# Two heads' query projections beside the first layer norm of a Perceiver layer

**Trace summary.** How to read it: one execution, slowest core, us unless ns; L and a number is a source line. 1 busy time by engine, 2 the same in 40 slices (tenths; PEclk the granted TensorE clock), 3 DMA queues, 4 the chain that set the end, 5 groups by cost and what they waited for, 6 DMA issues and landing times.

```text
span 2550.3 us, 39459 instructions
## 1 busy us (share of the span) xinstructions
PE 2435.4 (95%) x15153; PEld 1171.9 (46%) x15153; DVE 1528.9 (60%) x1897; ACT 1031.1 (40%) x1389; POOL 848.5 (33%) x465
## 2 busy tenths in 40 slices
PE   6999998599999989979999999999998999999999
PEld 2333333355555544435554445555443444444444
DVE  5666667677777721157766666776115446666654
ACT  4212212466666621134335555654113343443422
POOL 4777777466766500020008604553002000000000
PEclk9999999799999999989999999999999999999999
DMA  4111111455555441101113212655112211222721
GB/s 145 36 53 35 52 61 61 120 120 115 115 117 119 99 129 50 50 26 48 54 39 60 58 41 66 128 121 116 58 50 99 83 34 64 77 92 92 262 84 58
DMA packets 293644, 209.56 MB, mean 82 GB/s; under 512 B 241840, under 2 KB 260272, under 8 KB 293296
## 3 DMA queue, kind: packets, MB, share of 16 engines
q1 hardware_dynamic: 275568, 204.91, 29.0%
q0 software_dynamic: 1088, 2.16, 0.5%
q10 hardware_dynamic: 16896, 1.18, 0.4%
HBM read 139.92 MB, written 17.96 MB: 62 GB/s over the span
## 4 chain that ended last, share of the span: by engine, by line
PE 76%; POOL 8%; issue 7%; DVE 6%; ACT 3%; DMA 0%; ACTq 0%; SPq 0%; POOLq 0%; DVEq 0%
PE ps L177 38%; PE ps L1816 17%; PE ps L904 6%; PE ps L889 6%; POOL arena L688 5%; PE ps L1248 3%; PE ps L873 2%; PE ps L919 2%; DVE arena L642 1%; POOL wlo L163 1%; DVE arena L1237 1%; POOL arena L681 1%; PE ps L290 1%; PE ps L527 0%; ACT whi L136 0%
## 5 line engine op out<-in xcount | busy, mean ns | idle before, releaser
L177 PE MATMUL ps<-arena,whi 128*128 128x512 f16 x3584 | 929.6, 382 | 31.8 <-DVE arena L365 19.0
L177 PEld LDWEIGHTS ps<-arena,whi 128*128 128x128 f16 x3584 | 343.4, 98 | 486.1 <-issue 71.0
L177 PE MATMUL ps<-arena,wlo 128*128 128x512 f16 x1792 | 536.5, 381 | 0.0
L1816 PE MATMUL ps<-arena,whi 128*128 128x512 f16 x1344 | 399.7, 379 | 0.0
L177 PEld LDWEIGHTS ps<-arena,wlo 128*128 128x128 f16 x1792 | 176.1, 98 | 214.1 <-issue 4.7
L642 DVE TENSOR_TENSOR arena<-ps,arena 128x1024 f32<-128x1024 f32 x192 | 221.4, 1217 | 86.8 <-PE ps L569 86.8
L688 POOL TENSOR_TENSOR arena<-arena 128x1024 f32<-128x1024 f32 x96 | 225.8, 2374 | 113.9 <-DVE arena L642 113.9
L1816 PE MATMUL ps<-arena,wlo 128*128 128x512 f16 x672 | 254.7, 379 | 0.0
L167 DVE SCALAR_TENSOR_TENSOR wlo<-wst,whi 128x1024 f16<-128x1024 f32 x64 | 80.6, 1259 | 211.7 <-ACT whi L136 211.7
L1816 PEld LDWEIGHTS ps<-arena,whi 128*128 128x128 f16 x1344 | 131.5, 98 | 158.5
L136 ACT ACTIVATE whi<-wst 128x1024 f16<-128x1024 f32 x64 | 67.5, 1055 | 297.4 <-PE ps L177 295.5
(11 more groups left out here) (182 smaller groups left out, 3070.5 us busy)
## 6 DMA issues: line engine op xcount, KB each, us to landing
wst<-wstream SPq DMA_DIRECT2D x112, 512.0 KB, 3.3
arena<-wstream SPq DMA_DIRECT2D x48, 512.0 KB, 3.3
arena<-ctx SPq DMA_DIRECT2D x32, 512.0 KB, 3.9
t_s<-wst SPq DMA_DIRECT2D x56, 128.0 KB, 2.0
arena<-t_s SPq DMA_DIRECT2D x8, 896.0 KB, 8.8
arena<-abstream SPq DMA_DIRECT2D x16, 384.0 KB, 4.3
arena<-xT SPq DMA_DIRECT2D x8, 512.0 KB, 6.8
arena<-xT SPq DMA_DIRECT2D x1, 4096.0 KB, 12.6
```

The costliest lines, as they stand in the source:

```text
L177: mm = e.matmul(dst[:, c * HALF:(c + 1) * HALF], w, x[:, k0 + k, c * HALF:(c + 1) * HALF], start=(first and k == ks[0] and a == 0), stop=( ...
L1816: mm = e.matmul(bank(p), w[:, s, k * P:(k + 1) * P], forms[name][x][:, k, :], start=(k == 0 and a == 0), stop=(k == 7 and a == 2))
```

**Starting point.**

| what | value |
|---|---|
| median of 3 runs | 2543.61 us (2542.12 to 2545.39) |
| the profiled execution's own time | 2552.1 us |
| its span in the trace | 2550.3 us |
| TensorE matmul busy | 2435.4 us (95%) |
| VectorE busy | 1528.9 us (60%) |
| ScalarE busy | 1031.1 us (40%) |
| GpSimd busy | 848.5 us (33%) |
| mean granted TensorE clock | 0.981 of full |

**Computes.**

```python
x = x + _L0_xattn_ref(_layernorm(x), ctx_512, Wq, w_kc_q, w_kc_kv, W_qr, W_kr, Wo)

# in _L0_xattn_ref: 16 heads of 128, 1024 tokens (2 x 512), model width 1024
q_hk  = (hidden_q @ Wq.T).reshape(B, S, H, K)          # query projection, 1024 -> 128 a head
q_big = einsum('bshk,hkq->bshq', q_hk, w_kc_q)         # wide query, 128 -> 768 a head
q_big = _apply_rope(q_big, sin_q, cos_q)
q_r   = einsum('bshq,hqr->bhsr', q_big, W_qr)          # 768 -> 64 a head
...
```

**Change tried.** TensorE runs heads 0 and 1 on each chunk of the layer norm: head 0 into PSUM banks 2 and 3, head 1 into banks 0 and 1, where the readers of every head but the first look. The readers of head 0 now look at bank 2. The first pass of the head loop has no projection of its own left. Both parts of the second weight unit are made while the statistics run: ScalarE writes its high part after the spread mean and before the chunk loop (it did so after the loop), and VectorE its low part right after the first unit's.

```diff
-        def ln_act(e, z, between=None):
+        def ln_act(e, z, between=None, late=None):
...
             e.activation(lnM, bank(4, 2), ACT.Copy).then_inc(ln_a, 1)
+            if late:
+                late()
             for c in range(KC):
...
-            ln_dve(e, 0, lambda: split_lo(e, 0, 0))
-
-            split_lo(e, 1, 1)
+            def splits():
+                for u in range(2):
+                    split_lo(e, u, u)
+            ln_dve(e, 0, splits)
...
-            ln_act(e, 0, lambda: split_hi(e, 0, 0, 0, True))
-            split_hi(e, 1, 1, 0, True)
+            ln_act(e, 0, lambda: split_hi(e, 0, 0, 0, True), lambda: split_hi(e, 1, 1, 0, True))
...
-                    if not last:
+                    if not first and not last:
                         gemm(h + 1, 1 - hs, *KSL[p])
...
-            e.wait_ge(w_rdy, 1)
+            e.wait_ge(w_rdy, 2)
             for k in range(KC):
                 e.wait_ge(ln_l, ln_done(0, k))
-                unit_mm(e, 0, bank(0, 2), xnh, xnl, 0, [k], k == 0, k == KC - 1, k == KC - 1)
+                for h in range(2):
+                    unit_mm(e, h, bank(2 - 2 * h, 2), xnh, xnl, 0, [k], k == 0, k == KC - 1, k == KC - 1)
...
-                e.activation(qhl[hs][0], bank(0, 2), ACT.Copy, scale=1.0 / W_SCALE).then_inc(q_hi, 1)
+                e.activation(qhl[hs][0], bank(2 if isinstance(h, int) and h == 0 else 0, 2), ACT.Copy, scale=1.0 / W_SCALE).then_inc(q_hi, 1)
...
-                e.scalar_tensor_tensor(out=qhl[hs][1], in0=bank(0, 2), scalar=1.0 / W_SCALE, in1=qhl[hs][0],
+                e.scalar_tensor_tensor(out=qhl[hs][1], in0=bank(2 if isinstance(h, int) and h == 0 else 0, 2), scalar=1.0 / W_SCALE, in1=qhl[hs][0],
                                        op0=ALU.mult, op1=ALU.subtract).then_inc(q_lo, 1)
```

**Predicted.** VectorE was taken to pace the layer norm. The wide product 3.6 us earlier and about 0.5 more gave 4.2 by estimate; less a microsecond for the second split, net 3.2, so 2540.5 us, range 2537.5 to 2543.5.

**Effect.** Run time stayed within half a per cent, down by 0.17%.

With the change the kernel takes 2541.8 us, the median of 12 runs (2534.1 to 2543.8); the kernel before, timed beside it, takes 2545.37 us (12 runs, 2542.12 to 2548.32). The medians differ by 3.6 us. The ratio is 0.9983, with a 95% interval of 0.9975 to 0.9991, so a gain between 2.3 and 6.4 us. The profiled execution took 2542.07 us, its span is 2540.2 us.

What follows compares the result with a forecast made beforehand.

Steps and rivals of the forecast that it cites:

- Two heads need hardly more than a chunk's period, so head 0 ends only 1.4 us later.: Layer norm: two heads need 2.60 us a chunk against a period of 2.55; head 0's split ends about 1.4 us later.
- GpSimd sets the start of head 2's projection, so the rest of what left TensorE saves only 0.5 us more.: Head loop: GpSimd, busy from 57.20 us, sets head 2's projection; moving the second half of head 1's saves about 0.5 more.
- The second split costs another microsecond ahead of the norm.: VectorE, beside GpSimd's subtractions: a second weight split may cost another microsecond, and it delays every chunk.
- Later heads keep TensorE busy, so the shift should last to the end.: After the loop's start: later heads keep TensorE busy, so the net 3.2 us should last to the end.
- The strongest way to the other side was a clock that stays low longer under the denser start.: TensorE's start: each two-head chunk at half clock costs 2.6 us more, four give 2551 us; slower by over 0.2%: 0.07.

**Why the prediction was right.**

The prediction was a gain of 3.2 us, to 2540.5 us, and no change beyond 0.2%. Measured were 3.6 us between the medians (2.3 to 6.4 by the interval), with 2541.8 us after and 2545.37 before. The level came out 1.3 us higher than predicted: the prediction started from a median of three runs, 2543.61 us, and twelve gave 2545.37. The gain's main cause is that the first wide product of the head loop starts 2.44 us earlier (49.70 against 52.14 us), because TensorE ran head 1's projection in gaps of the layer norm that it had sat out idle. Behind it the loop runs 3.16 us earlier at 85 us and 3.18 us earlier at 381 us. The point at 85 us is head 1's first product with the last weights, called "the product" below.

- *Two heads need hardly more than a chunk's period, so head 0 ends only 1.4 us later.* Right in kind, and half a microsecond short. From 30.25 to 45.79 us TensorE goes through six chunks of both heads at 2.59 us each; the first chunk took 4.16 us (26.09 to 30.25) where 3.8 were assumed. Head 0's last chunk starts 2.77 us later than before, 0.88 of it through the late norm and 1.9 through head 1's matmuls between its own. Of the missing half microsecond 0.36 is the first chunk; most of the rest is that the prediction's 44.5 us for the end before includes the tail of a matmul and its 46 us for the end after does not. The wide product was put at 48.5 us without the late norm; with 0.88 for the norm and 0.36 for the first chunk that is 49.74, and it starts at 49.70. That is 2.44 us earlier than before, where the prediction's terms give 2.6 (3.6 less 1).
- *GpSimd sets the start of head 2's projection, so the rest of what left TensorE saves only 0.5 us more.* Right, with 0.7 for 0.5: from the wide product to head 2's projection it is 18.89 us before (52.14 to 71.03) and 18.20 after (49.70 to 67.90). Before, TensorE came to it 0.85 us after GpSimd had the low part of head 2's weights ready (70.18 us); after, TensorE waits for that part (ready at 67.75). The 10.4 us of matmuls (eight chunks of 1.30) taken from the first pass bring no more than that. With only four of head 1's eight chunks moved the product was still 3.5 us ahead of before, and the kernel 2.8 to 9.2 us faster. A gain that went with the amount of work moved would have been 1.1, outside that interval.
- *The second split costs another microsecond ahead of the norm.* The price was right: 0.88 us at VectorE's first scaling in the norm (23.31 against 22.43 us). With that split left out of VectorE the scaling was back at 22.47 us and the loop 0.7 us earlier. With the early splits alone, and no projection moved, the norm came 0.9 us late and the kernel took 2547.37 us (ratio 1.0010, 0.9998 to 1.0023), so that part by itself buys nothing. How it does so was wrong: the prediction read the first split's price as a stretch of GpSimd's first subtraction and added another. That subtraction took 3.30 us before and 3.26 after. It is VectorE's second split that was held up. Begun at 20.02 us, while the subtraction ran to 22.30, it ended at 23.38: 3.36 us instead of 1.16. The first scaling stands behind it in VectorE's own order. GpSimd did lose a microsecond once more, but in its second subtraction (3.32 us instead of 2.35), for which VectorE did not have to wait. The first subtraction in the kernel before, and then the same one, the second split and the second subtraction in the kernel after (start us, length us):

```profile
18.99 3.30 POOL L340 TENSOR_TENSOR arena<-arena 128x1024 f32<-128x1024 f32 x1 [16.71 <-ACT arena L329]
```

```profile
19.04 3.26 POOL L342 TENSOR_TENSOR arena<-arena 128x1024 f32<-128x1024 f32 x1 [16.75 <-ACT arena L329]
...
20.02 3.36 DVE L167 SCALAR_TENSOR_TENSOR wlo<-wst,whi 128x1024 f16<-128x1024 f32 x1
...
22.27 3.32 POOL L342 TENSOR_TENSOR arena<-arena 128x1024 f32<-128x1024 f32 x1
```

- *Later heads keep TensorE busy, so the shift should last to the end.* Right for the head loop: 3.16 us at 85 and 3.18 at 381. What the stages behind it do with it isn't shown by the traces, because they differ by more than that between executions of one kernel: two traces of the changed kernel stand 0.33 us apart at 381 us (381.24 and 380.91) and 6.6 us apart when the matmuls of a later stage start (1140.4 and 1133.8). Those matmuls start at 1145.9, 1143.1 and 1144.5 us in three traces of before, later than in either of the two. That the medians of the whole kernel differ by so nearly what the head loop gained is in part luck.
- *The strongest way to the other side was a clock that stays low longer under the denser start.* It did not come: from 30 to 47 us the granted clock was 1.00 with TensorE busy all the time. What the prediction left out is that before, too, has falls of the clock at the loop's start, in one of three executions, and that each costs it about 1.65 us because TensorE's work there is on the path: the product stood at 88.20, 88.16 and 91.36 us, the last with two falls. In the changed kernel the eight matmuls behind TensorE's wait for GpSimd's sums took 3.28 and 3.52 us instead of 1.94 in its two traces, and the product stood at 85.04 and 84.71; head 2's projection waited for GpSimd all the same (0.17 us at 67.90). So against an execution of before without a fall the loop is 3.1 to 3.5 us earlier, and against one with two falls 6.3 to 6.7. How often the falls come, and so how much of the measured 3.6 us is owed to them, is not shown: the kernel with the early splits alone, whose head loop is that of before, had them in both of its traces.

**What to carry to other kernels.**

Work moved into another engine's gaps is worth how much earlier the first consumer behind it starts, not how much work left the old place: here 10.4 us of matmuls gave 3.2. Compare the period with the old and the new work of one period. Here TensorE had 2.55 us a chunk and then needed 2.60, so the new work delayed the last piece of the old, and moving only half may be as good (3.5 us at the product; the two were not timed beside each other). A preparation that goes along with the move has to be placed by what runs on the neighbouring engine at that moment, not by whether its own engine is idle.

**What the runs showed of the hardware.**

- Two instructions whose two inputs both lie in SBUF, the on-chip memory beside PSUM, one on VectorE and one on GpSimd, took turns here. GpSimd's first subtraction, begun 0.09 us after VectorE's first split, took 3.26 us where the median of its 24 is 2.35; VectorE's second split, started at 20.0 us while that subtraction ran, took 3.36 us where the first took 1.16; GpSimd's second subtraction, started at 22.27 while that split ran, took 3.32. The Trainium skill says, in "GPSIMD Engine Reference", section "1. Specifications", that GpSimd's interfaces to SBUF are shared with VectorE and that instructions of VectorE with two such inputs contend for them. The trace agrees.
- TensorE's clock at the start of the loop differs between executions of one kernel. After a wait of 2.46 us the four matmuls that follow took 1.04 us in two traces of the kernel before and 1.62 in the third, where the granted clock was 0.52 from 47 to 49 us. The Trainium skill describes in "TensorE: Matmul & The Clock Gate", section "What's actually happening", a clock gate whose watch on TensorE's activity runs freely and is not restarted by the kernel. The traces agree as far as they go: behind the same wait the clock fell in one execution and stayed in another.
